# Layer 0's upper clip bounds made by ScalarE instead of VectorE

## What was changed

`make_clip` moves from VectorE's program to ScalarE's. VectorE made the bounds by two bitwise operations on pairs of fp8 bytes; ScalarE makes them as -80·edge - 80, with an edge being -2 and no edge 0. Its place is behind the third unit's exponential and the scaling of the unit four before, ahead of the side work; the first chunk's stands behind the stacking of the first keys. VectorE's first clip of a chunk still waits for the same semaphore.

```diff
-SIGNS = 0x8080
-MINUS_CLIPS = 0xEAEA
...
@@ ScalarE
+            def make_clip(s):
+
+                g, c = divmod(s, NC)
+                act.wait_ge(s_edge, s + 1)
+                nc.scalar.activation(clip_hi[:, s % 2, :, :], edge[:, 2 * c:2 * c + 2, g * GROUP:(g + 1) * GROUP],
+                                     ACT.Identity, scale=-CLIP, bias=consts[:, 2:3], saturate=False).then_inc(s_ch, 1)
...
             stack_first_k(1)
+            make_clip(0)
             for k in range(UNITS):
                 exp0(k)
                 if k >= DEN_LAG:
                     scale0(k - DEN_LAG)
+                if k % H == 2 and k // H + 1 < STEPS:
+                    make_clip(k // H + 1)
                 if k in ENDED_AT:
                     side(ENDED_AT[k])
@@ VectorE
-            def make_clip(s):
-
-                g, c = divmod(s, NC)
-                dve.wait_ge(s_edge, s + 1)
-                nc.vector.tensor_scalar(clip_hi[:, s % 2, :, :].bitcast(U16),
-                                        edge[:, 2 * c:2 * c + 2, g * GROUP:(g + 1) * GROUP].bitcast(U16),
-                                        SIGNS, MINUS_CLIPS, ALU.bitwise_and, ALU.bitwise_xor).then_inc(s_ch, 1)
...
             make_edge(0)
-            make_clip(0)
...
                 if k % H == 1 and s < STEPS:
                     make_edge(s)
-                if k % H == 2 and s < STEPS:
-                    make_clip(s)
```

## The computation

```python
scores = jnp.einsum('bhnd,bhjcd->bhnjc', q, kc) / jnp.sqrt(Dh)   # Dh = 64
scores = jnp.clip(scores, -10.0, 10.0)
mask = adj_matrix.reshape(N, Nc, CHUNK)[None, None]              # CHUNK = 256
scores = jnp.where(mask == 0, -10.0, scores)
attn = jax.nn.softmax(scores, axis=-1)
ctx = jnp.einsum('bhnjc,bhjcd->bhnd', attn, vc)
...   # output projection, residual, two layer norms; then layer 1, a GAT with the same adjacency
```

## The kernel as it stood

| | |
|---|---|
| median of 3 runs | 573.51 us (558.92 to 578.02) |
| profiled execution, time | 560.01 us |
| profiled execution, span of the slowest core (core 2) | 558.2 us |
| busy share of the span: PE, VectorE (DVE), ScalarE (ACT), GpSimd (POOL) | 89%, 85%, 78%, 52% |
| VectorE's clip of a unit (L1258) | 128 of 1209 ns, first at 20.5 us, last at 361.2 us |
| `clip_hi` (L1119) | 32, 257 to 1666 ns, median 581 ns |
| chain that ended last, by engine | PE 47%, DVE 20%, ACT 13%, issue 11%, DMA 5% |

### Profiler output for the unedited kernel

How to read it: one execution, slowest core, us unless ns; L and a number is a source line. 1 busy time by engine, 2 the same in 40 slices (tenths; PEclk the granted TensorE clock), 3 DMA queues, 4 the chain that set the end, 5 groups by cost and what they waited for, 6 DMA issues and landing times.

```text
span 558.2 us, 21516 instructions; the slowest of 8 cores (548.1 to 558.2 us)
## 1 busy us (share of the span) xinstructions
PE 496.6 (89%) x9180; PEld 406.0 (73%) x9180; DVE 474.5 (85%) x962; ACT 437.9 (78%) x892; POOL 289.8 (52%) x203
## 2 busy tenths in 40 slices
PE   7997989969978789987989988769999999999991
PEld 4675767746756556865756866458999999999991
DVE  1696879979898998998998999968799998888964
ACT  1485766768778799778899678795699899999793
POOL 0365545667798897899897899875000000000202
PEclk8998989989999999999999999999999999999997
DMA  7543626151122231123331210200002011110013
GB/s 202 155 77 116 132 69 189 41 151 41 40 77 77 77 91 65 53 65 76 79 114 41 77 39 4 76 1 4 2 14 68 9 36 42 41 25 21 4 41 113
DMA packets 28015, 36.93 MB, mean 66 GB/s; under 512 B 2512, under 2 KB 16528, under 8 KB 27920
## 3 DMA queue, kind: packets, MB, share of 16 engines
q1 hardware_dynamic: 26640, 35.04, 22.6%
q10 hardware_dynamic: 1280, 0.53, 0.4%
HBM read 27.13 MB, written 2.13 MB: 52 GB/s over the span
## 4 chain that ended last, share of the span: by engine, by line
PE 47%; DVE 20%; ACT 13%; issue 11%; DMA 5%; SPq 2%; POOL 0%; DVEq 0%; ACTq 0%; POOLq 0%
PE ps L815 14%; PE ps L822 10%; PE ps L763 8%; DVE room L1258 7%; PE ps L744 7%; ACT room L912 5%; ACT ps L946 4%; DMA room<-room 4%; PE ps L687 3%; PE ps L645 3%; DVE room L1283 2%; DVE stats L1152 2%; DVE edge L1087 2%; DMA xt_wh<-xT 1%; SPq L431 1%
## 5 line engine op out<-in xcount | busy, mean ns | idle before, releaser
L525 POOL TENSOR_TENSOR room<-room 128x1024 f16<-128x1024 f32 x112 | 218.8, 1964 | 94.0 <-ACT room L912 85.4
L912 ACT ACTIVATE room<-room,consts 128x1024 f32<-128x1024 f32 x128 | 148.2, 1158 | 67.6 <-DVE room L1258 66.6
L763 PEld LDWEIGHTS ps<-room 128*128 128x128 bf16 (+1 forms) x4096 | 138.8, 99 | 61.2 <-issue 44.1
L763 PE MATMUL ps<-room 128*128 128x65 bf16 (+1 forms) x4096 | 145.8, 195 | 30.4 <-DVE room L1283 26.1
L1258 DVE SCALAR_TENSOR_TENSOR room<-ps,clip_hi 128x1024 f32<-128x1024 f32 x128 | 154.6, 1209 | 11.4 <-PE ps L744 10.7
L1000 ACT ACTIVATE room<-adj_in,b_step 128x1024 fp8e4<-128x1024 f32 (+1 forms) x144 | 139.8, 1042 | 8.4 <-DVE room L1341 8.3
L744 PE MATMUL ps<-room 128*128 128x512 f16 x512 | 133.4, 384 | 8.4 <-DMA room<-room 8.1
L815 PE MATMUL ps<-room 128*128 128x130 bf16 (+3 forms) x2048 | 112.9, 207 | 2.3 <-DVE room L1341 2.1
L946 ACT ACTIVATE ps<-ps,rden 128x64 f32<-128x64 f32 x448 | 100.4, 294 | 5.4 <-DVE rden L1273 4.9
L815 PEld LDWEIGHTS ps<-room 128*128 128x128 fp8e4 x2048 | 95.1, 97 | 3.8 <-DVE room L1341 2.6
L567 POOL TENSOR_SCALAR var<-mv 128x4 f32<-128x4 f32 (+1 forms) x11 | 3.7, 334 | 148.8 <-DVE mv L1158 148.2
(11 more groups left out here) (121 smaller groups left out, 483.3 us busy)
## 6 DMA issues: line engine op xcount, KB each, us to landing
adj_in<-adjT SPq DMA_DIRECT2D x32, 512.0 KB, 4.1
room<-room SPq DMA_DIRECT2D x32, 128.0 KB, 2.3
adj_in<-a_scratch SPq DMA_DIRECT2D x8, 512.0 KB, 4.9
xt_wh<-xT SPq DMA_DIRECT2D x4, 512.0 KB, 7.4
xk<-x SPq DMA_DIRECT2D x4, 512.0 KB, 5.1
room<-room SPq DMA_DIRECT2D x28, 64.0 KB, 2.2
out<-x SPq DMA_DIRECT2D x3, 512.0 KB, 3.0
out<-x SPq DMA_DIRECT2D x2, 256.0 KB, 2.3
```

What stands on the lines that cost most here:

```text
L525: nc.gpsimd.tensor_tensor(probs_lo[:, k % LOWS, :, :], probs[:, k % PROBS, :, :], probs_hi[:, k % PROBS, :, :], ALU.subtract).then_inc(s_l ...
L763: last = nc.tensor.matmul(ps[:, 4 + k % 2, t * DV:t * DV + width], p[:, slot, j, t * P:t * P + P], v[:, c, h, j, :], start=(j == 0 and t = ...
L912: nc.scalar.activation(probs[:, k % PROBS, :, :], probs[:, k % PROBS, :, :], ACT.Exp, scale=0.125, bias=consts[:, 0:1]).then_inc(s_e0, 1)
```

## A guess before measuring

The prediction took no engine alone to bound layer 0. Gaining 9 us on VectorE and losing 11 on ScalarE, plus a little for GpSimd's later low parts, gave +4 us on 560: 564 us, between 552 and 577.

## On the chip

New time over old: 1.0095, so slower.

The changed kernel takes 1.0095 times the time of the kernel before, 95% interval 1.0059 to 1.0131: 0.95% slower, 5.3 us on the 560.01 us of the execution profiled before. Its profiled execution took 562.83 us, with a span of 561.0 us on its slowest core (core 1).

What follows compares the result with a forecast made beforehand.

Steps and rivals of the forecast that it cites:

- No engine bounds layer 0 alone, and VectorE's saving is worth only part of its length: Layer 0, 130 to 340 us: PE, VectorE, ScalarE, GpSimd all nearly full; 0.84 us saved per chunk, 9 us gained.
- The price of the activation: Each bound on ScalarE in layer 0 costs 1.04 us, read from layer 1's fp8 activations of 1024 elements, 1042 ns.
- The share of it that is paid: Over layer 0's 32 chunks, about a third on each side: 9 us gained of 27, 11 lost of 33.
- GpSimd's later low parts: Layer 0: low parts come later on GpSimd, which waits for exponentials already; a little added to the loss.
- The sum of +4 us: Whole kernel: 9 us gained, 11 lost, plus a little for GpSimd's later low parts, on the profiled execution's 560.
- The figure: Whole kernel: 564 us, between 552 and 577, with chance 0.60 for within 2%.
- The strongest way to the other side: Layer 0: VectorE binds most chunks, ScalarE's 33 us idle swallow the work; some 20 us gained, about 541; faster-by-over-2% chance 0.14.

## Review

### Why the prediction was wrong in its figure and half right in its reasons

**The main cause.** The kernel became 0.95% slower (interval 0.59% to 1.31%) because the bounds cost more on ScalarE than they had cost on VectorE, and the place in ScalarE's queue made them dear. In 56 units of the later groups on core 0 (14 chunks of four units, one bound each) the kernel took 144.38 us before, 147.15 after, and 140.53 with the bounds made by neither engine: 3.85 us gained on VectorE, 6.62 lost on ScalarE. Behind the third unit's scaling a bound puts off the fourth unit's exponential and the scaling behind it, by up to its 1.04 us; VectorE's additions then wait 11.5 us for ScalarE's scaling (7.0 with the bounds made by neither), and TensorE 12.8 us ahead of its multiplications with the values, nearly all for these additions (9.2). The same activation placed ahead of the third unit's exponential, where ScalarE sits idle behind VectorE's edges, cost 3.36 us instead of 6.62 (VectorE's additions still wait 11.5 us there, but its clips 5.6 us instead of 8.7) and turned the loss into a gain: 0.9914 of the kernel before, interval 0.9835 to 0.9992.

- **No engine bounds layer 0 alone, and VectorE's saving is worth only part of its length: right.** The prediction counted 0.84 us of VectorE's time per chunk and about 9 us gained in all. The 3.85 us gained in the 56 units are 0.275 us per chunk, 8.3 us when scaled to the 30 chunks for which neither engine made a bound (an estimate).
- **The price of the activation: right by luck.** It forecast 1.04 us each, from the mean of layer 1's activations, 1042 ns. That mean mixes 112 activations of 1024 elements, of 1137 ns, with 32 of 512, of 709 ns. A bound was recorded with 1160 ns (median of 32), and the 1.04 us came true as the time from its start to that of the next instruction, which begins before it ends. ScalarE, forecast at about 195 of 210 us, was busy 190.8. The Trainium skill, page "ScalarE: Activation LUTs", section "What ACT_TABLE_LOAD costs", has for an activation with a pointer for its bias about 280 ns and 0.833 ns an element, in fp32 and bf16; 1024 elements make 1133 ns, an estimate. The trace agrees, for fp8: the shortest of the 32 bounds is 1135 ns long.
- **The share of it that is paid: the step that failed.** The prediction had each term paid in full in about a third of the chunks, without a row for that share, and so 9 us gained and 11 lost, with a little more for GpSimd's later low parts. A third was right for VectorE (0.275 of 0.84 us), but not for ScalarE: 6.62 us in 14 chunks are 0.47 of 1.04 us each, 45%, and 14.2 us over 30 chunks (an estimate). The sum of +4 us should have been +5.9; 5.3 was measured. The share goes with the idle time that ScalarE still has at the bound's place. With the bounds made by neither engine it has some ahead of the fourth exponential in 5 of the 14 chunks, 3.4 us, and ahead of the third in 9, 10.3 us.
- **The figure: a wrong base.** The +4 us were added to the profiled execution's 560 us, which gave 564. Beside the median of 573.51 us that stood for the kernel before, 564 is 1.7% less, the opposite of what the sum said. On that median the measured ratio makes 579 us, above the range of 552 to 577; on the profiled execution's 560 us it makes 565.3. The sum was a ratio of 1.007 and had to be stated as one, or on one base throughout.
- **The strongest way to the other side: not what happened, for a reason that was not seen.** It had ScalarE's 33 us of idle time between 130 and 340 us swallow the work and some 20 us gained. Part of that idle time was ScalarE's wait for VectorE's bounds themselves: in the 14 chunks the idle time ahead of the fourth exponential falls from 9.8 us to 3.4 when neither engine makes them. At the place behind the third scaling 14.6 us of new work met 5.8 us of idle time, at the place ahead of the third exponential 11.2.
- **A tempting reading that fell.** In the changed kernel 17 of 32 chunks' first clips start 0.09 us behind the end of their bound, which looks like the cost of a late hand-over. Bounds made a chunk earlier at the same place in the queue removed each of these waits and gained 0.4 us of the 3.26 that the place costs; VectorE then waited for ScalarE's late scaling instead.

The Trainium skill, page "Perfetto Trace Analysis", section "Optimizing Scalar/DVE Operations", says that where VectorE is saturated, moving some work that either engine can do to ScalarE may make sense. VectorE was busy 194.6 of 210 us before the change, and this case shows it both ways: the place in the queue decided between 0.95% slower and 0.86% faster (interval 0.08% to 1.65%).

What stays open: the first 32 units spread by 7.9 us after and 9.3 us before between the cores of one execution, so the terms there were scaled from the later groups and not measured. How much of the 0.86% gained with the bounds ahead comes from the place is open too: the 56 units show 0.49 us of it, about 1 us over 30 chunks (an estimate) or 0.2%.

### What to carry to other kernels

An engine's idle time is not a pool: find out at which instruction it lies and what ends it, and put new work ahead of that wait and not behind it. Ask also whether the wait will still be there: idle time that ends when the other engine has done the very work that is to move goes away with the move. When work moves between two engines that are both nearly full (here 93% and 83% from 130 to 340 us), price it on both sides with one run in which neither does it. A wait that shows up at the hand-over may only be where a delay becomes visible; take it away alone, and see whether the time follows or the wait moves on.

### What the runs showed of the hardware

VectorE's bitwise instruction, always of one size, took 257 to 1666 ns in the kernel before. Taking it away did not free its whole time: in the 56 units on core 0, 14 of them took 11.8 us, and with them gone VectorE's busy time fell by 7.8 us (133.3 to 125.5) and the stretch became 3.85 us shorter. Part of the difference lies in VectorE's edges, which were not touched: their mean rose from 1174 to 1339 ns. It is not the missing instruction alone that lengthens them, since with ScalarE's bounds ahead of the third exponential, where VectorE makes none either, they took 1191 ns. GpSimd ran beside VectorE, busy 125.2 of the 144.4 us. The Trainium skill, page "SBUF — State Buffer", section "🔬 SBUF: two separate sides", has VectorE in some modes and GpSimd lock a shared pair of ports for a whole instruction, which would fit these lengths; no run here took GpSimd's work away, so that this is the cause was not shown.
